# Two samples multiplied at once: the last two looked-up tables moved from ahead of the rounds into rounds 0 to 6

## The diff under test

The first six tables (24 twos) are looked up ahead of the rounds, with 17 fills between them in place of 22. The eight twos of the last two tables go into rounds 0 to 6, one in each and two in round 4, ahead of the second half of the round's products or behind it. VectorE prepares a two one round earlier; ScalarE prepares four twos ahead. Table 6 is now found in banks 0 and 1, so that banks 2 and 3 are free for the products after five tables. The five fills go into the rounds, and the copies of kept rows for the half batches from 6 on are spread anew over the rounds. Layer 1 no longer waits for all tables in block 0, but in block 1, and layer 2 waits for them in block 0.

```diff
@@ constants
-FILLS_BEHIND = {6: (0, 1, 2), 8: (3, 4, 5), 11: (6, 7, 8), 14: (9, 10, 11), 16: (12, 13), 20: (14, 15), 24: (16, 17),
-                27: (18, 19), 31: (20, 21)}
-EARLY = 22
-
-KEPT_BEHIND = {19: (0, 1), 23: (2, 3), 27: (4, 5)}
-KEPT_AHEAD = 6
-
-
-FILLS_IN = [2, 2, 2, 2, 2, 2, 2, 2, 3, 2, 3, 2, 2, 3, 4]
+FILLS_BEHIND = {6: (0, 1, 2), 8: (3, 4, 5), 11: (6, 7, 8), 14: (9, 10, 11), 17: (12, 13), 21: (14, 15), 23: (16,)}
+EARLY = 17
+
+
+TWOS_AHEAD = 24
+TWOS_IN = [1, 1, 1, 1, 2, 1, 1]
+
+KEPT_BEHIND = {17: (0, 1), 20: (2, 3), 23: (4, 5)}
+KEPT_IN = {0: (6,), 1: (7,), 7: (8, 9), 8: (10, 11), 9: (12,), 10: (13,), 11: (14,), 12: (15,)}
+
+
+FILLS_IN = [2, 2, 1, 2, 3, 3, 4, 3, 3, 3, 3, 2, 2, 3, 4]
-FOUND_BANKS = [(2, 3), (0, 1)] * 4
+FOUND_BANKS = [(2, 3), (0, 1)] * 3 + [(0, 1)] * 2
+PRODUCTS_FREE = 5
+        def twos_in(r):
+            return range(TWOS_AHEAD + sum(TWOS_IN[:r]), TWOS_AHEAD + sum(TWOS_IN[:r + 1]))
@@ VectorE
-            for two in range(TWOS):
+            for two in range(TWOS_AHEAD + TWOS_IN[0]):
                 prepare(two)
...
-                if r + KEPT_AHEAD < NM:
-                    take_kept(r + KEPT_AHEAD)
+                for two in twos_in(r + 1):
+                    prepare(two)
+                for n in KEPT_IN.get(r, ()):
+                    take_kept(n)
@@ ScalarE
-            for two in range(TWOS):
+            for two in range(TWOS_AHEAD):
                 prepare(two + AHEAD)
                 keep_found(two)
...
-                if r + KEPT_AHEAD < NM:
-                    take_kept(r + KEPT_AHEAD)
+                for n in KEPT_IN.get(r, ()):
+                    take_kept(n)
...
+                for two in twos_in(r):
+                    prepare(two + AHEAD)
+                    keep_found(two)
                 for f in fills_in(r):
@@ TensorE
                 if half == 0:
 
-                    pe.wait_ge(found_kept, all_kept(LOOKED_UP[1] - 1))
+                    pe.wait_ge(found_kept, all_kept(PRODUCTS_FREE))
...
-                    if b < 2:
+                    if b == 1:
 
                         pe.wait_ge(found_kept, all_kept(LOOKED_UP[1]))
...
                 else:
                     pe.wait_ge(w2_in, 16)
+
+                    pe.wait_ge(found_kept, all_kept(LOOKED_UP[1]))
...
-            for two in range(TWOS):
+            for two in range(TWOS_AHEAD):
                 look_up(two)
...
+                for two in twos_in(r)[:1]:
+                    look_up(two)
                 dots(2 * r + 1)
+                for two in twos_in(r)[1:]:
+                    look_up(two)
                 for f in fills_in(r):
```

More of the change, by code:

```diff
@@ L86, in build_tower @@
     assert DC == 2 and KR == P and N_FIELDS == Q and NM == 2 * HALF_BATCHES
-    assert NF == EARLY + sum(FILLS_IN) and ROUNDS == NM - 1
+    assert NF == EARLY + sum(FILLS_IN) and ROUNDS == NM - 1 and TWOS == TWOS_AHEAD + sum(TWOS_IN)
     with ExitStack() as ctx:
```

## The program it belongs to

```python
e = jnp.stack([tbl_0[ids[:, 0]], ..., tbl_31[ids[:, 31]]], axis=1)     # (512, 32, 256)
dots = jnp.einsum('bnd,bmd->bnm', e, e)
z = dots[:, iu, ju]                                                     # pairs i < j: 496
h = jnp.concatenate([z, dense_ctx], axis=1)                             # (512, 512)
h = jnp.maximum(h @ W_top1 + b_top1, 0.0)                               # (512, 512)
h = jnp.maximum(h @ W_top2 + b_top2, 0.0)                               # (512, 256)
y = h @ W_top3                                                          # (512, 1)
```

## Where the time went without the edit

| | before |
|---|---|
| time, median of 3 runs | 221.22 us (221.13 to 221.69) |
| profiled execution, its own time | 222.4 us |
| its span | 220.6 us |
| TensorE matmul (PE) busy | 176.2 us, 80% |
| VectorE (DVE) busy | 94.9 us, 43% |
| ScalarE (ACT) busy | 78.0 us, 35% |
| GpSimd (POOL) busy | 104.0 us, 47% |
| chain that ended last | PE 78%, issue 18%, DMA 2% |
| granted TensorE clock, mean | 0.876 |

### One profiled run, no edit

The page is one execution under the profiler, slowest core; times in us unless marked ns, Lnnn a source line. Parts: engine busy times, 40 slices in busy tenths (PEclk is TensorE's granted clock), DMA queues, the critical chain, the costliest instruction groups (busy, mean ns, idle before and its releaser), DMA issues.

```text
span 220.6 us, 4925 instructions
## 1 busy us (share of the span) xinstructions
PE 176.2 (80%) x2038; PEld 149.5 (68%) x2038; DVE 94.9 (43%) x309; ACT 78.0 (35%) x191; POOL 104.0 (47%) x110
## 2 busy tenths in 40 slices
PE   7899766421499899947749689898697999999895
PEld 6788642110189789926649578787676998998883
DVE  1998022000097398504155452455161484354231
ACT  2483440112086478812032421135132144135132
POOL 1777777777177567772563634564473100000000
PEclk9999995555579999985785969999889999999999
DMA  6998454433168688342454512321231100000000
GB/s 165 302 370 306 144 163 126 139 103 113 48 215 265 201 258 251 103 145 79 159 178 154 212 56 73 98 62 62 71 98 51 48 5 3 0 4 3 4 3 0
DMA packets 12720, 26.69 MB, mean 121 GB/s; under 512 B 2901, under 2 KB 3609, under 8 KB 12698
## 3 DMA queue, kind: packets, MB, share of 16 engines
q0 software_dynamic: 4992, 13.64, 20.6%
q1 hardware_dynamic: 7562, 12.47, 17.5%
q10 hardware_dynamic: 144, 0.26, 0.6%
HBM read 26.36 MB, written 0.00 MB: 120 GB/s over the span
## 4 chain that ended last, share of the span: by engine, by line
PE 78%; issue 18%; DMA 2%; ACT 1%; SPq 0%; DVE 0%
PE bank L531 24%; PE bank L579 20%; PE xt_ps L550 14%; PE bank L586 11%; PE bank L613 4%; PE bank L639 3%; DMA small_sb<-small_tables 2%; PE xt_ps L639 1%; PE bank L647 1%; ACT h L467 0%; ACT high L421 0%; PE xt_ps L647 0%; ACT y L476 0%; SPq L269 0%; DVE h L408 0%
## 5 line engine op out<-in xcount | busy, mean ns | idle before, releaser
L324 POOL DMA_INDIRECT rows<-table,row_ids x104 | 103.3, 993 | 67.2 <-PE xt_ps L550 27.6
L579 PE MATMUL bank<-xt 128*64 128x64 f32 x1024 | 46.1, 239 | 16.6 <-issue 16.1
L434 ACT COPY xt<-xt_ps 128x512 f32<-128x512 f32 (+1 forms) x45 | 23.4, 552 | 94.6 <-PE xt_ps L550 68.0
L579 PEld LDWEIGHTS bank<-xt 128*64 128x64 f32 x1024 | 39.3, 149 | 24.2 <-issue 21.5
L372 DVE COPY pairs<-bank 32x64 f32<-32x64 f32 (+1 forms) x184 | 39.6, 215 | 19.4 <-PE bank L579 17.1
L550 PE MATMUL xt_ps<-ident,rows 128*128 128x128 f32 x208 | 33.8, 302 | 12.8 <-issue 12.6
L344 DVE TENSOR_SCALAR one_hot<-small_ids_sb,first_sb 128x512 fp32r<-128x512 int32 (+1 forms) x64 | 25.1, 429 | 39.4 <-remote 28.9
L550 PEld LDWEIGHTS xt_ps<-ident,rows 128*128 128x128 f32 x208 | 25.6, 153 | 16.2 <-issue 14.4
L531 PE MATMUL bank<-one_hot,high 128*128 128x512 f32 (+1 forms) x128 | 31.3, 359 | 4.7 <-issue 3.3
L531 PE MATMUL bank<-one_hot,low 128*128 128x512 f32 (+1 forms) x128 | 30.8, 360 | 4.8 <-issue 4.8
L531 PEld LDWEIGHTS bank<-one_hot,high 128*128 128x128 f32 x128 | 21.5, 197 | 12.3 <-issue 9.2
(11 more groups left out here) (34 smaller groups left out, 40.4 us busy)
## 6 DMA issues: line engine op xcount, KB each, us to landing
small_sb<-small_tables SPq DMA_DIRECT2D x32, 256.0 KB
w_sb<-w SPq DMA_DIRECT2D x8, 256.0 KB
rows<-table,row_ids POOLq DMA_INDIRECT x104
small_ids_sb<-small_ids SPq DMA_DIRECT2D x3, 256.0 KB
small_ids_sb<-small_ids SPq DMA_DIRECT2D x4, 128.0 KB
w_sb<-w SPq DMA_DIRECT2D x1, 512.0 KB
small_ids_sb<-small_ids ACTq DMA_DIRECT2D x1, 256.0 KB
ids_sb<-ids SPq DMA_DIRECT2D x1, 100.0 KB, 4.1
```

The costliest lines, as they stand in the source:

```text
L324: nc.gpsimd.indirect_dma_start(rows[:, i % ROWS, :], None, table, bass.IndirectOffsetOnAxis(ap=row_ids[:, i:i + 1], axis=0)).then_inc(gath ...
L434: nc.scalar.copy(*fill_parts(f)).then_inc(xt_act, 1)
L579: done = nc.tensor.matmul(dots_ps[n % 2][quads, g, :], x, x, start=(c == 0), stop=(c == DC - 1))
```

## Expected

TensorE was taken to set the end, its work filling the chain almost throughout. From 221.2 us, 5 us for idle time and 1 us for the clock came off and 0.5 us for later gathers came back: 215.7 us, range 210.5 to 222.0.

## Timing with the edit

Run time went up by 1.3%.

The kernel after takes 224.73 us (median of 10 runs, 222.45 to 227.57), the kernel before 221.22 us beside it (median of 10, 219.19 to 222.01). The ratio is 1.013, with a 95% interval of 1.0081 to 1.0178: slower by 1.3%. The ratio leaves out three slow runs of the kernel after (226.11 to 227.57 us), so its 1.3%, some 2.9 us, is less than the 3.5 us between the medians.

The account below looks back on a forecast made before the run.

Parts of the forecast that it names:

- idle time in the rounds would take the look-ups in: Rounds 0 to 6: a bit over half of 8.8 us falls into 13.0 us of idle time, saving about 5 us.
- a gain of 6 us with the clock: Rounds 0 to 6: about 5 us from idle time, perhaps 1 us more from a clock that falls less often.
- the room that was forecast: VectorE in rounds 0 to 6: works 18.96 of 51.10 us, so eight preparations, 9 us more, still fit.
- the look-ups bring this lead by themselves: Start of round 0: eight twos leave the full stretch, taking 8.8 us off; five fills move later too.
- the price of the later gathers: Rounds 7 to 10: later bursts of gathers, now beside these rounds, take back about 0.5 us.
- The way to the other side: Rounds: stalls depend on gather bursts, so look-ups add to them, and preparations cause waits; about 224 us; slower had 0.19.
- The reading of the stalls: Rounds 0 to 6: almost all 13.0 us idle is TensorE's instructions arriving too slowly beside GpSimd's gathers.
- long look-up matmuls are spared: Rounds: a look-up matmul takes four times a product's 34 ns, so it uses up fetched instructions slowly.

## Looking back

### Why the prediction was wrong

The prediction was 215.7 us, in 210.5 to 222.0, faster; measured were 224.73 us against 221.22, a ratio of 1.013 (1.0081 to 1.0178).

**The main cause.** The change moves eight matmul look-ups ("twos") and five transposing steps ("fills") from the stage ahead of the rounds into the rounds. Each fill frees row buffers for gathers, so eight gathers more are still to be issued from the end of round 6 on, 24 for 16, and in longer bursts. While GpSimd issues gathers back to back, one in 1.25 us, TensorE soon comes nearly to a stand, and that part of the kernel grew by 10.0 us. From round 7 to the end it took 76.1 us before and 86.1 us after. With the fills moved and the look-ups left in place it took 86.4 us (227.04 us in all), and with the look-ups moved and the fills left in place 76.0 us. With these late gathers replaced by plain loads from SyncE, which leave out the look-up by ids, it took 68.2 us in the kernel before and 69.0 us in the kernel after. So 9.2 of the 10.0 us come with the gathers, and 0.8 us are left without them. With them gone the change made the kernel 6.2 us faster (206.89 against 213.07 us), where it had made it 3.5 us slower.

**Right in place and sign: idle time in the rounds would take the look-ups in.** I forecast that a bit over half of 8.8 us of look-ups would fall into idle time, and a gain of 6 us with the clock. Rounds 0 to 6 took 52.2 us with eight more look-up steps and three more fills, 51.9 us without, and round 7 started 9.2 us earlier. Idle time there fell from 13.0 to 8.5 us, and the mean granted clock rose from 0.80 to 0.93 of 2.4 GHz. VectorE had the room that was forecast (26.34 of 52.20 us busy). The forecast laid the end of round 6 at 143.6 us, where it was 144.5 us; the idle time is 13.0 us either way.

**Missed: that the look-ups bring this lead by themselves.** With the look-ups moved alone, round 0 started at 93.4 us for 92.7 and round 7 at 144.5 us, as before: no lead at all. TensorE's waits ahead of its fills, up to 96 us, grew from 12.6 to 20.2 us in their place. With the fills moved alone, round 7 started 3.9 us earlier (140.6 us) and round 0 at 94.5 us. Only both parts together brought round 0 to 83.1 us and round 7 to 135.3 us, so the 9.2 us can't be divided between them. That the lead is more than the 6 us of the forecast is no success of its sum.

**Wrong: the price of the later gathers.** This is the step that failed. The forecast had the term, bursts of gathers that move beside rounds 7 to 10, and charged 0.5 us for it without a row that gives this size. From round 7 on the loss was 10.0 us, 9.2 of it with the gathers. In the kernel before, the seven bursts of four from 103 us on left 0.4 to 2.8 us of waits each, for TensorE gets through 47 to 65 matmuls from the start of a burst before the first of them; the two bursts of two left none. After the change the bursts behind rounds 6, 7 and 8 have 8, 6 and 6 gathers where they had 4, 4 and 6, and that of 8, from 134.3 us on, left 4.6 us. TensorE did 16 products in the 6.7 us from 138.9 to 145.6 us, and one takes 34 ns when it runs free.

**The pace.** From the start of the last gather to the end it was 49.6 us before, 48.6 us after, 49.7 us with the look-ups moved alone and 48.8 us with the fills moved alone. This does not show that the gathers set the time: before and after, the last burst waits for a fill of round 9, so it goes out when TensorE comes to that place, and what TensorE has left there is nearly the same. Each holds up the other: gathers wait for fills, and TensorE stalls while gathers are issued.

**The way to the other side** was named with about 224 us, which is about what came. Its premise, that the stalls depend on the bursts of gathers, is what the runs show. Its consequence is not: the look-ups were to be added to the stalls in the rounds, or to make products wait by their preparations, and rounds 0 to 6 took 52.2 us for 51.9. That its number fits is luck.

**The reading of the stalls.** The prediction read the idle time as instructions that arrive too slowly beside the gathers. That it comes with GpSimd's gathers held: with the 38 gathers of the rounds replaced by plain loads from SyncE, the waits fell from 16.1 to 3.4 us and the kernel from 221.1 to 199.87 us, at 153 GB/s for 124. That long look-up matmuls are spared did not hold throughout: in rounds 0 to 6 of the kernel after, 2.6 us of these waits stand ahead of look-ups. That instructions arrive too slowly was a guess, and the trace speaks against the plain form of it. The DMA queues of the kernel before in 93 to 104 us, in which the stall from 94 to 101 us lies:

```profile
q0 software_dynamic: 331, 0.89, 27.8%
q1 hardware_dynamic: 144, 0.26, 6.4%
```

and in 104 to 107 us:

```profile
q8 instruction: 1, 0.02, 2.2%
```

No packet of the instruction queue comes within this stall that would end it; the next comes after 104 us. In the kernel after, one comes between 140 and 141 us, and TensorE recovers only at 145.6 us. The Trainium skill, "Runtime: NRT & Kernel Launch", Instruction fetch mechanics, says that an engine's instructions are fetched ahead in blocks of 16 KiB; the trace agrees, with 16 packets and 0.26 MB in that queue over the kernel. The Trainium skill, "DMA: Bandwidth & Descriptors", SWDGE vs HWDGE vs iDMA, says that for a DMA from GpSimd that engine's own cores compute the descriptors and write them into rings in SBUF, while those of SyncE are made by hardware; that the waits fall to 3.4 us with the plain loads from SyncE agrees with a cause on that path, but does not show it. The replacement also changed scattered rows into contiguous ones. Whether the issuing engine or the scattered rows stop TensorE, and by what way, stays open.

**What else stays open.** The two profiled executions differ by 0.85 us, the medians by 3.5 us. The ten microseconds of round 7 and later are shown in four traces, but how the rest of the difference between the medians falls was not seen. The look-ups moved alone took 224.02 us in the median (ratio 1.0159, 1.0084 to 1.0234) without any later gathers; the trace of one execution of 222.28 us shows where the gain was lost, in longer waits ahead of the fills, but no loss beside the kernel before. Nor do the runs tell the number of late gathers from the length of their bursts, for both grew together.

### What to carry to other kernels

When a step is moved, ask what it releases: a step that frees buffers for another engine's DMAs sets when these go out, and that may be worth more than its own busy time: here eight more late gathers came with 9.2 us, while without them the moved fills cost 0.8 us from round 7 on. Idle time that an engine shows in the middle of independent work, with no releaser, is to be laid beside the timelines of the other engines before it is filled: here it followed the bursts of gathers, and work put into it came with later bursts, so that idle time came back behind that work. Move one part of a change at a time: here neither the look-ups nor the fills alone started the rounds any earlier, and both together did, by 9.5 us. And compare milestones of two kernels (start of a round, last gather) instead of sums over the span, for the sums of such waits were 17.1 and 17.3 us and hid a gain of 9 and a loss of 10.

### What the runs showed of the hardware that was not expected

- While GpSimd issued indirect gathers of 128 rows back to back, 1.25 us each, TensorE ran on for 47 to 65 short matmuls (the bursts of four in the rounds of the kernel before) and then did 1 to 5 at a time, 0.7 or 1.4 us apart. The last of these waits ended 1.9 us after the start of the last gather in seven bursts of four, and 2.6 us after it in the burst of eight. Plain loads from SyncE into the same buffers, with more bytes a second (153 for 124 GB/s), left 3.4 of 16.1 us of these waits.
- The cost was not proportional to the number of gathers: from round 7 on, 16 gathers in bursts of two to six cost 76.1 - 68.2 = 7.9 us (0.5 us each), 24 in bursts of four to eight 86.1 - 69.0 = 17.1 us (0.7 us each).
- Where TensorE stalled more, the granted clock was lower: 0.80 in rounds 0 to 6 with 13.0 us idle before the change, 0.93 with 8.5 us idle after it. From round 7 on, with the late gathers replaced by plain loads, it was 1.00, for 0.98 before and 0.94 after with the gathers.
